# Trainium2 block kernel: the first feed-forward product is turned round, x stays fp32 up to its transposes, and the order of all engines is new

## The chip, the cores and the metric

One Trainium2 chip, all eight of its cores, one launch. A core has a matrix engine (PE), a vector engine (DVE), a scalar engine (ACT), GpSimd (POOL) and a queue engine for transfers (SP); each works through its own instructions in order, and semaphores order them against each other. The metric is the device time of the slowest core, in microseconds.

## What is computed

Four images of 64 x 64 tokens. A token stage makes 256 channels of 64, an attention block and a feed-forward block (FFN) follow, each on normalised input and each added to its input:

```python
y = depthwise_conv3x3(x) + conv_b;  y = y @ proj_w.T + proj_b            # 64 -> 256
h = gelu(y);  h = h * rsqrt(mean(h*h) + 1e-4) * norm_w
q, k, v = heads(ln(h) @ Wq + bq), ...                                    # 16 heads of 16
q = softmax(q, -1);  k = softmax(k, -1)                                  # over a head's 16 channels
context = k^T v;  a = (q @ context) / (q * k.sum(tokens)).sum() + q
h = h + a @ Wo + bo
f = layer_norm(ln(h), ln1_g, ln1_b) @ ternary(w1).T + b1                 # 256 -> 1024
f = layer_norm(gelu(f), ln2_g, ln2_b) @ ternary(w2).T + b2               # 1024 -> 256
h = h + f
```

`ternary` rounds weights to -a, 0, a, with a the mean magnitude.

## The kernel before

**Tiling.** Two cores share an image. Both compute the keys of the whole image, each computes the output of its own half, 2048 tokens. Tokens go in eight groups a of four tiles of 128 (`GA = 8`, `T = 4`): two tiles of the own half, two of the other. The halves' channels lie on partitions 0-63 and 64-127, so `project(a, j)` (line 304) multiplies all 128 partitions with a weight matrix whose other half is zero.

**First stage, per group a.** `convolve`: nine taps of an fp32 convolution, some on PE with diagonal matrices that ACT makes (`diagonal`), the rest on DVE. `project`, `gelu_y` and `square_y` on ACT, `weigh` on POOL, statistics on DVE, `norm_z` on ACT gives x = `xn`, fp32. DVE casts it to `x_hi` (`high_x`, line 1466), POOL subtracts to get `x_lo` (`low_x`, 1172). PE transposes both (319), ACT copies them to `xT_hi`, `xT_lo` (796), and `logits` (341) makes three f16 products out of them. `top`, `shift` (DVE), `exps` (ACT), `head_sums`, `invert_sums` (DVE) and `normalise` (POOL) make the keys' softmax in `e_keys`. They are split as well (`high_keys` on ACT, `low_keys_out` on DVE or POOL), and `keys_tokens` (355) adds three f16 products per tile and half into bank psM0. The sum over all groups, M, is taken by `take_m` (DVE, 1552). Units 8 to 11 of logits are the queries.

**Second stage, per group m of four own tiles (`GB_ = 4`).** `transpose_m`, `context`, `heads_only` turn M into the heads' contexts. `transpose_q`, `attend`, `invert_den`, `divide`, `add_q`, `transpose_y`, `output_product`, `add_h` give h2. `stats_h2` to `mean_h2` and `norm_h2` (ACT; DVE for the last group) normalise it, `transpose_x2`, `high_x2`, `low_x2` split it. `up(m, c)` (486): chunk c of 128 hidden channels is on partitions, 512 tokens are streamed, ACT's `gelu_g` (853) adds the bias per partition and leaves g channel-major. `high_g` (860) and `low_g` (1631) split it for `down` (496). The norm over the 1024 hidden channels needs sums over partitions: DVE adds the chunks (`add_gelu`, 1641), ACT squares them (866), POOL adds the squares (`add_square`, 1226), PE reduces over partitions (`token_sums`, 516). `scale_out` and `center_out` (DVE) finish four tiles, SP stores them.

**Order.** There is no scheduler at run time. Each engine's function ends in a list of calls written out by hand, and PSUM banks are shared by name: psP for projections and `up`, psX for transposes, psK for logits and attention, psM for the convolution, M and `down`. At the start ACT's queue issues the loads of the constants and weights, SP's the image slices and, after a wait, the FFN weights.

## Time and profile before

| | us |
|---|---|
| median of the timed runs | 266.35 |
| lowest, highest | 266.01, 266.62 |
| span of the profiled execution, slowest core (3) | 262.2 |
| spans of the eight cores | 257.2 to 262.2 |
| busy in that span: PE, DVE, ACT, POOL | 215.2, 221.1, 173.0, 181.8 |
| share of the chain that ended last: DVE, PE, ACT, POOL | 32%, 29%, 13%, 13% |

The profile is of one execution, on its slowest core. Its own time is its span and the launch around it, of which it shows only the span. Busy time of PE counts the union of its matmuls, their drained tails included, so a closely packed stream of them is costed here by the distance of their starts. "x_hi", "late" and "e_keys" in rows are memory names that several tiles share; the line tells them apart.

### The profile page before, as it was taken

The page shows a single profiled execution, that of the slowest core. Times are in us where ns is not written, and L with a number is a line of the kernel's source. Part 1 is how long each engine was busy: PE and PEld are TensorE (multiplying, and loading weights), DVE is VectorE, ACT ScalarE, POOL GpSimd, SP SyncE. Part 2 cuts the span into 40 slices and gives each one's busy share as a digit, 9 for nine tenths or more (in the row PEclk, how much of TensorE's full clock was granted, in tenths as well). Part 3 has the DMA queues.
Part 4 walks back from the last instruction along what each step waited for, and adds up shares of the span by engine and source line. Part 5 has one row for each costly group of instructions (what it writes and reads, how often), then busy time and mean ns, then how long its engine had stood idle before and what let it go on. Part 6 is the DMA issues. An engine that isn't in the chain of part 4 may idle for free.

```text
span 262.2 us, 4396 instructions; the slowest of 8 cores (257.2 to 262.2 us)
## 1 busy us (share of the span) xinstructions
PE 215.2 (82%) x1482; PEld 159.9 (61%) x1482; DVE 221.1 (84%) x462; ACT 173.0 (66%) x313; POOL 181.8 (69%) x161
## 2 busy tenths in 40 slices
PE   0597978877598789986799879899998998698791
PEld 0373645656386678965678547766877566554580
DVE  3445999999999889979989799996898799769965
ACT  0723699989999789631133899967856685567600
POOL 5015698969999989991498559997558738726610
PEclk9999999999799999999999999989999899979957
DMA  7947000000000000000000000000101010000022
GB/s 152 195 183 289 1 4 0 0 4 0 0 4 1 0 2 0 2 0 0 2 0 4 0 0 2 0 1 2 40 0 44 0 40 35 10 0 0 0 83 81
DMA packets 4107, 7.75 MB, mean 30 GB/s; under 512 B 498, under 2 KB 2548, under 8 KB 3828
## 3 DMA queue, kind: packets, MB, share of 16 engines
q1 hardware_dynamic: 3216, 5.61, 6.9%
q10 hardware_dynamic: 868, 1.86, 2.8%
q8 instruction: 12, 0.20, 0.3%
q14 instruction: 11, 0.09, 0.1%
HBM read 5.36 MB, written 2.10 MB: 28 GB/s over the span
## 4 chain that ended last, share of the span: by engine, by line
DVE 32%; PE 29%; ACT 13%; POOL 13%; issue 9%; ACTq 3%; DVEq 0%; POOLq 0%
PE psP L486 6%; PE psM L290 4%; PE psM L496 4%; DVE late L1641 4%; POOL e_keys L1182 4%; DVE e_keys L1631 3%; POOL k_lo L1187 2%; DVE conv L1434 2%; DVE stA L1442 2%; PE psK L457 2%; PE psP L516 2%; DVE late L1514 2%; ACT late L853 2%; DVE sm L1493 2%; POOL smA L1152 2%
## 5 line engine op out<-in xcount | busy, mean ns | idle before, releaser
L1226 POOL TENSOR_TENSOR late<-late,e_keys 128x512 f32<-128x512 f32 x23 | 33.7, 1465 | 17.4 <-ACT e_keys L866 15.9
L853 ACT ACTIVATE late<-psP,b1c,gelu_scale 128x512 f32<-128x512 f32 x32 | 24.5, 776 | 17.3 <-PE psP L486 12.9
L496 PE MATMUL psM<-w2T,x_lo 128*128 128x256 f16 x128 | 32.2, 291 | 2.2 <-DVE e_keys L1631 2.2
L496 PE MATMUL psM<-w2T,e_keys 128*128 128x256 f16 x128 | 32.2, 291 | 0.0
L1631 DVE SCALAR_TENSOR_TENSOR e_keys<-late,g2c,x_lo 128x512 f16<-128x512 f32 x32 | 28.1, 885 | 2.1 <-ACT x_lo L860 2.1
L341 PE MATMUL psK<-wqk_hi,xT_hi 128*128 128x256 f16 x80 | 22.4, 280 | 5.3 <-DVE e_keys L1483 4.9
L290 PE MATMUL psM<-xpad,q_all 128*128 128x256 f32 (+1 forms) x36 | 15.3, 554 | 11.2 <-ACT q_all L761 9.7
L1641 DVE TENSOR_TENSOR late<-late 128x512 f32<-128x512 f32 x24 | 21.8, 906 | 1.4 <-ACT late L853 1.4
L341 PE MATMUL psK<-wqk_hi,xT_lo 128*128 128x256 f16 x80 | 22.4, 280 | 0.0
L341 PE MATMUL psK<-wqk_lo,xT_hi 128*128 128x256 f16 x80 | 22.4, 280 | 0.0
L1147 POOL TENSOR_TENSOR z_own<-y,bc 128x512 f32<-128x512 f32 x8 | 11.3, 1407 | 14.9 <-ACT y L774 14.9
L860 ACT ACTIVATE x_lo<-late,g2c 128x512 f16<-128x512 f32 x29 | 20.5, 716 | 1.1 <-PE psM L496 0.8
L304 PE MATMUL psP<-proj,conv 128*128 128x256 f32 x64 | 18.2, 409 | 2.6 <-ACT psP L782 1.8
L1172 POOL TENSOR_TENSOR x_lo<-xn,x_hi 128x1020 f16<-128x1020 f32 x8 | 18.3, 2290 | 2.6 <-DVE x_hi L1466 2.6
L486 PE MATMUL psP<-xn,w1T 128*128 128x512 f16 x64 | 18.4, 427 | 1.5 <-DVE xn L1618 0.8
L1202 POOL TENSOR_TENSOR x_lo<-x_lo,q_all 128x512 f32<-128x512 f32 x8 | 11.0, 1374 | 12.3 <-DVE x_lo L1577 12.3
L866 ACT ACTIVATE e_keys<-late 128x512 f32<-128x512 f32 x32 | 19.1, 624 | 0.3
L496 PEld LDWEIGHTS psM<-w2T,x_lo 128*128 128x128 f16 x128 | 13.6, 106 | 6.9 <-DVE e_keys L1631 3.3
L1182 POOL TENSOR_TENSOR e_keys<-e_keys,rs 128x512 f32<-128x512 f32 x16 | 17.5, 1112 | 0.2 <-DVE rs L1500 0.2
L486 PE MATMUL psP<-x_hi,w1T 128*128 128x512 f16 x64 | 17.1, 401 | 0.2 <-ACT late L853 0.2
L1434 DVE SCALAR_TENSOR_TENSOR conv<-xpad,cols,conv 128x512 f32<-128x512 f32 (+1 forms) x23 | 16.7, 727 | 0.5
L457 PE MATMUL psK<-wo,x_hi 128*128 128x256 f32 x64 | 16.2, 384 | 0.7 <-ACT x_hi L829 0.7
(196 smaller groups left out, 646.1 us busy)
## 6 DMA issues: line engine op xcount, KB each, us to landing
late<-in_w SPq DMA_DIRECT2D x2, 1024.0 KB, 7.9
out<-y SPq DMA_DIRECT2D x6, 256.0 KB, 2.1
xpad<-in_x SPq DMA_DIRECT2D x3, 264.0 KB, 11.6
late<-in_wqk ACTq DMA_DIRECT2D x1, 512.0 KB, 11.9
out<-y SPq DMA_DIRECT2D x4, 128.0 KB, 1.8
bc<-in_bc ACTq DMA_DIRECT2D x1, 384.0 KB, 11.4
late<-in_last ACTq DMA_DIRECT2D x1, 384.0 KB, 13.5
xpad<-in_x SPq DMA_DIRECT2D x1, 330.0 KB, 3.4
```

The lines of the kernel that those rows point to most:

```text
L290: ins = mm(psM[1][:, 0:rows * W].rearrange("p (r w) -> p r w", w=W), diag[:, k, :], xpad[:, first + dy:first + dy + rows, dx:dx + W], star ...
L341: ins = mm(dst, xa[:, a, h, tok], wa[:, h, w], start=(u == 0 and k == 0), stop=(k == len(parts) - 1), skip_group_check=True)
L457: mm(psK[j][:, u * D:(u + 1) * D], yT[:, h, t * P:(t + 1) * P], wo[:, h, :], start=(u == 0 and h == 0), stop=False, skip_group_check=True)
L486: ins = mm(ps[:], w1T[:, h, c * P:(c + 1) * P], xa[:, h, :], start=(k == 0), stop=(k == len(parts) - 1))
L496: ins = mm(psM[t // 2][:, (t % 2) * D:(t % 2 + 1) * D], ga[:, c % HB, t * P:(t + 1) * P], w2T[:, c, :], start=(c == 0 and t % 2 == 0 and g ...
L853: fn(g[:, c % GB, :], psP[c % 2][:], ACT.Gelu, scale=gelu_scale[:], bias=b1c[:, c:c + 1]).then_inc(S["g_done"], 1)
L860: fn(g_hi[:, c % HB, :], g[:, c % GB, :], ACT.Copy, scale=g2c[:, c:c + 1]).then_inc(S["ghi_done"], 1)
L1182: tt(e, e, r, ALU.mult).then_inc(done, 1)
L1226: tt(s12[:, 1, :], s12[:, 1, :], sq[:, c % SB, :], ALU.add).then_inc(S["sum_done"], 1)
L1434: stt(acc, win, cols[:, TAPS + k:TAPS + k + 1], acc, ALU.mult, ALU.add).then_inc(S["conv_step"], 1)
L1631: stt(g_lo[:, c % HB, :], g[:, c % GB, :], g2c[:, c:c + 1], g_hi[:, c % HB, :], ALU.mult, ALU.subtract).then_inc(S["glo_done"], 1)
L1641: tt(s12[:, 0, :], s12[:, 0, :], g[:, c % GB, :], ALU.add).then_inc(S["s1_done"], 1)
```

## The change

**FFN.** `up(m, s)` now holds 128 tokens of x2 as the stationary side and streams 512 hidden channels: g has tokens on partitions. ACT's accumulators then give the sums of g and of its squares as a by-product. The bias b1 can't be per partition any more; it is added by a fifth product from rows (`b1_rows`), prepared by `fold_b1`, `add_b1`, `high_b1`, `low_b1`. `down` still needs channels on partitions, so g is transposed in fp32 by `transpose_g`, and `high_g`, `low_g` read PSUM. `add_gelu`, `add_square`, `token_sums` and `stats_g` go; the small statistics and `norm_h2` are on POOL. **x.** It stays fp32 (`xs`), is transposed in fp32, and ACT and DVE split the transposed bank (`take_xT`, `low_xT`). **Keys.** `keys_tokens` is one fp32 product of `e_keys` and `xs` in place of three f16 ones. **Projections** use 64 partitions each. **Weights:** one comparison less, the ternary difference reads fp32. **Loads** are all on SP's queue. **Order:** every list is new, and each PE step takes as arguments the semaphore and count that free its bank.

The diff, cut to its core:

```diff
-                sp.wait_ge(S["wqk_in"], 32)
-                sp.dma_start(w1n, w1_in.rearrange("p h n -> p (h n)")).then_inc(S["w12_in"], 16)
-                sp.dma_start(w2n, w2_in.rearrange("p c d -> p (c d)")).then_inc(S["w12_in"], 16)
+                def load(dst, src, done):
+                    sp.dma_start(dst, src).then_inc(S[done], 16)
+
+                def load_x(i):
+                    first = XCH[i - 1] if i else 0
+                    load(xpad[:, first:XCH[i], :], x[:, first:XCH[i], :], f"x_in{i}")
...
+                load(cols[:], cols_in, "cols_in")
+                load_x(0)
+                load(proj[:], proj_in, "proj_in")
+                load(brow[0:1, :], rows_in_, "rows_in")
+                load_x(1)
+                load(norm_bc, broadcast(0), "norm_in")
+                load_x(2)
+                load(wqk_n, wqk_in, "wqk_in")
+                load(w_last, last_in.to_broadcast([P, 3 * D]), "wqk_in")
+                load_x(3)
+                load(wv[:], wv_in, "wvo_in")
+                load(wo[:], wo_in, "wvo_in")
+                for part in (0, 32):
+                    load(bo_bc[part:part + 1, :], bc_in[:, D:2 * D], "bo_in")
+                load(b2_bc, broadcast(2), "b2_in")
+                for part in B1ROWS:
+                    load(b1f[part:part + 1, :], b1_in, "b1_in")
+                load(w1n, w1_in.rearrange("p h n -> p (h n)"), "w12_in")
+                load(w2n, w2_in.rearrange("p c d -> p (c d)"), "w12_in")
...
-                def project(a, j):
...
+                def project(a, free0, count0, free1, count1):
...
                     for u in range(2):
                         token = (2 * (a % 2) + u) * P
-                        mm(psP[j][:, u * D:(u + 1) * D], conv[:, a // 2 % 2, token:token + P], proj[:, j, :], start=(u == 0), stop=False,
-                           skip_group_check=True)
+                        for j in range(2):
+                            part = slice(j * C, (j + 1) * C)
+                            mm(psP[j][:, u * D:(u + 1) * D], conv[part, a // 2 % 2, token:token + P], proj[part, :], start=(u == 0), stop=False,
+                               skip_group_check=True)
...
-                def keys_tokens(a, n):
...
+                def keys_tokens(a, j):
+
+                    pe.wait_ge(S["k_done"], 2 * a + j + 1)
+                    for t in (2 * j, 2 * j + 1):
                         for h in range(KH):
-                            ins = mm(psM[0][:, h * D:(h + 1) * D], ka[:, a % KR, t, h * P:(h + 1) * P], xa[:, a % XR, t, :],
-                                     start=(a == 0 and n == 0 and t == 0 and h == 0), stop=(a == GA - 1 and n == 2 and t == T - 1), skip_group_check=True)
-                    if n == 2:
-                        ins.then_inc(S["m_done"], 1)
-
...
-                def up(m, c):
-                    if c == 0:
+                def up(m, s, free, count):
+                    half, t = divmod(s, T)
...
-                    parts = [(h, xa) for h in range(KH) for xa in (x2T_hi[m % 2], x2T_lo[m % 2])]
-                    for k, (h, xa) in enumerate(parts):
-                        ins = mm(ps[:], w1T[:, h, c * P:(c + 1) * P], xa[:, h, :], start=(k == 0), stop=(k == len(parts) - 1))
-                    ins.then_inc(S["f1_done"], 1)
+                    need(pe, S[free], count)
+                    ps = psP[s % 2]
+                    n = slice(half * HALF, (half + 1) * HALF)
+                    for k, h in enumerate(range(KH)):
+                        for xa in (x2T_hi[m % 2], x2T_lo[m % 2]):
+                            mm(ps[:], xa[:, h, t * P:(t + 1) * P], w1T[:, h, n], start=(k == 0 and xa is x2T_hi[m % 2]), stop=False)
+                    mm(ps[:], unit_rows[:], b1_rows[:, n], start=False, stop=True).then_inc(S["f1_done"], 1)
+
+                def transpose_g(m, c, free, count):
+                    pe.wait_ge(S["g_done"], 2 * T * m + (T if c < NC // 2 else 2 * T))
+                    need(pe, S[free], count)
+                    for t in range(T):
+                        ins = tr(psX[c % 2][:, t * P:(t + 1) * P], g[m % 2][:, t, c * P:(c + 1) * P], ident[:])
+                    ins.then_inc(S["gT_done"], 1)
...
-                def token_sums(m, i):
-
-                    if i == 0:
...
-                        for k, part in enumerate(parts):
-                            ins = mm(psP[1][:, i * T + t:i * T + t + 1], part[:, t * P:(t + 1) * P], ones[:, 0:1], start=(k == 0), stop=(k == len(parts) - 1))
-                    if i == 1:
-                        ins.then_inc(S["st_done"], 1)
...
-                def take_xT(a, i):
-                    act.wait_ge(S["xT_done"], 2 * a + i + 1)
-                    fn((xT_hi, xT_lo)[i][:, a, :, :], psX16[i].rearrange("p (h n) -> p h n", h=KH), ACT.Copy).then_inc(S["xT_out"], 1)
+                def take_xT(a, h):
+                    act.wait_ge(S["xT_done"], 2 * a + h + 1)
+                    fn(xT_hi[:, a, h, :], psX[h][:], ACT.Copy).then_inc(S["xThi_done"], 1)
...
-                def high_keys(i, j):
-                    need(act, S["m_done"], i - KR + 1)
-                    act.wait_ge(S["k_done"], 2 * i + j + 1)
-                    fn(k_hi[:, i % KR, 2 * j:2 * j + 2, :], e_keys[:, i % ER, 2 * j:2 * j + 2, :], ACT.Copy).then_inc(S["khi_done"], 1)
 
...
-                def gelu_g(m, c):
-                    act.wait_ge(S["f1_done"], NC * m + c + 1)
...
-                    need(act, S["glo_done"], NC * m + last + 1)
-                    need(act, S["s1_done"], 7 * m + (max(last, 1) if last >= 0 else last + 1))
-                    need(act, S["sq_done"], NC * m + last + 1)
-                    fn(g[:, c % GB, :], psP[c % 2][:], ACT.Gelu, scale=gelu_scale[:], bias=b1c[:, c:c + 1]).then_inc(S["g_done"], 1)
...
+                def gelu_g(m, s):
+                    half, t = divmod(s, T)
+                    act.wait_ge(S["f1_done"], 2 * T * m + s + 1)
...
+                    need(act, S["sum_done"], m)
+                    if s == 0:
+                        need(act, S["gT_done"], NC * (m - 1))
+                    fn(g[m % 2][:, t, half * HALF:(half + 1) * HALF], psP[s % 2][:], ACT.Gelu, scale=gelu_scale[:],
+                       accum_out=gsum[:, half, t:t + 1]).then_inc(S["g_done"], 1)
...
+                def square_g(m, s):
...
+                    fn(gjunk[:, s % 2, :], g[m % 2][:, t, half * HALF:(half + 1) * HALF], ACT.Square,
+                       accum_out=gsum[:, 2 + half, t:t + 1]).then_inc(S["sq_done"], 1)
...
                 def high_g(m, c):
-                    if vector_high(m, c):
-                        return
...
-                    fn(g_hi[:, c % HB, :], g[:, c % GB, :], ACT.Copy, scale=g2c[:, c:c + 1]).then_inc(S["ghi_done"], 1)
...
-                    fn(sq[:, c % SB, :], g[:, c % GB, :], ACT.Square).then_inc(S["sq_done"], 1)
...
-                def low_x(a):
-                    pool.wait_ge(S["xhi_done"], a + 1)
-                    tt(x_lo[:, a % XR, :, 0:D - 1], xn[:, a % 2, :, 0:D - 1], x_hi[:, a % XR, :, 0:D - 1], ALU.subtract).then_inc(S["xlo_done"], 1)
...
-                def low_keys_out(i, j):
-                    pool.wait_ge(S["khi_done"], 2 * i + j + 1)
-                    part = slice(2 * j, 2 * j + 2)
-                    tt(k_lo[:, i % KR, part, :], e_keys[:, i % ER, part, :], k_hi[:, i % KR, part, :], ALU.subtract).then_inc(S["klo_pool"], 1)
...
-                def add_square(m, c):
-                    pool.wait_ge(S["sq_done"], NC * m + c + 1)
...
-                        tt(s12[:, 1, :], s12[:, 1, :], sq[:, c % SB, :], ALU.add).then_inc(S["sum_done"], 1)
+                def norm_h2(m, t):
...
+                        pool.wait_ge(S["shiftB_done"], m + 1)
+                        pool.wait_ge(S["h2_done"], 2 * m + 2)
+                    ins = nc.gpsimd.tensor_scalar(x2[:, t, :], h2[:, t, :], smB[:, 1, t:t + 1], smB[:, 3, t:t + 1], ALU.mult, ALU.add)
...
+                def add_sums(m):
+                    pool.wait_ge(S["sq_done"], 2 * T * (m + 1))
+                    need(pool, S["u_done"], T * m)
+                    tt(smF[:, 0:2, :], gsum[:, 0::2, :], gsum[:, 1::2, :], ALU.add).then_inc(S["sum_done"], 1)
+
+                def means_g(m):
+                    pool.wait_ge(S["sum_done"], m + 1)
+                    nc.gpsimd.tensor_scalar(smF[:, 0, :], smF[:, 0, :], -1.0 / HID, None, ALU.mult)
...
-                def high_x(a):
-                    dve.wait_ge(S["xn_done"], a + 1)
-                    need(dve, S["m_done"], a - XR + 1)
-                    copy(x_hi[:, a % XR, :, 0:D - 1], xn[:, a % 2, :, 0:D - 1]).then_inc(S["xhi_done"], 1)
+                def low_xT(a, h):
+                    dve.wait_ge(S["xThi_done"], 2 * a + h + 1)
+                    tt(xT_lo[:, a, h, :], psX[h][:], xT_hi[:, a, h, :], ALU.subtract).then_inc(S["xTlo_done"], 1)
...
-                def low_keys_out(i, j):
-                    dve.wait_ge(S["khi_done"], 2 * i + j + 1)
-                    part = slice(2 * j, 2 * j + 2)
-                    tt(k_lo[:, i % KR, part, :], e_keys[:, i % ER, part, :], k_hi[:, i % KR, part, :], ALU.subtract).then_inc(S["klo_dve"], 1)
...
-                def over(i):
-                    need(dve, S["w16_done"], i)
-                    ts(over16, (w1n, w2n)[i], tern[:, i, 1:2], 0.5, ALU.mult, ALU.is_gt).then_inc(S["compared"], 1)
...
                 def ternary(i):
-                    dve.wait_ge(S["compared"], 2 * i + 2)
-                    tt((w1T, w2T)[i][:].rearrange("p a b -> p (a b)"), over16, under16, ALU.subtract).then_inc(S["w16_done"], 1)
+                    dve.wait_ge(S["compared"], i + 1)
+                    stt((w1T, w2T)[i][:].rearrange("p a b -> p (a b)"), (w1n, w2n)[i], tern[:, i, 3:4], under16[i], ALU.is_gt,
+                        ALU.subtract).then_inc(S["w16_done"], 1)
...
                 def low_g(m, c):
...
-                    stt(g_lo[:, c % HB, :], g[:, c % GB, :], g2c[:, c:c + 1], g_hi[:, c % HB, :], ALU.mult,
+                    dve.wait_ge(S["ghi_done"], NC * m + c + 1)
+                    stt(g_lo[:, c % HB, :], psX[c % 2][:], g2c[:, c:c + 1], g_hi[:, c % HB, :], ALU.mult,
...
-                def add_gelu(m, c):
...
-                        tt(s12[:, 0, :], s12[:, 0, :], g[:, c % GB, :], ALU.add).then_inc(S["s1_done"], 1)
...
+                def center_out(m, t):
+                    dve.wait_ge(S["means_done"], m + 1)
+                    dve.wait_ge(S["f2_done"], NC * m + NC)
+                    stt(g[m % 2][:, t, 0:D], g2w_bc[:], smF[:, 0, t:t + 1], psM[t // 2][:, (t % 2) * D:(t % 2 + 1) * D],
+                        ALU.mult, ALU.add).then_inc(S["u_done"], 1)
 
                 def scale_out(m, t):
+                    dve.wait_ge(S["u_done"], T * m + t + 1)
                     dve.wait_ge(S["coef_done"], m + 1)
-                    dve.wait_ge(S["f2_done"], NC * m + NC)
                     dve.wait_ge(S["res_done"], m + 1)
-                    stt(res[m % 2][:, t, :], psM[t // 2][:, (t % 2) * D:(t % 2 + 1) * D], smF[:, 4, t:t + 1], res[m % 2][:, t, :],
-                        ALU.mult, ALU.add).then_inc(S["u_done"], 1)
-
-                def center_out(m, t):
-                    dve.wait_ge(S["u_done"], T * m + t + 1)
-                    stt(res[m % 2][:, t, :], g2w_bc[:], smF[:, 5, t:t + 1], res[m % 2][:, t, :], ALU.mult, ALU.add).then_inc(S["fin_done"], 1)
+                    stt(res[m % 2][:, t, :], g[m % 2][:, t, 0:D], smF[:, 4, t:t + 1], res[m % 2][:, t, :],
+                        ALU.mult, ALU.add).then_inc(S["fin_done"], 1)
```

On ACT, at the start of its list: in `late<-in_wqk` and `late<-in_last` the name late is the buffer that later holds g; `q_all` is where the diagonals lie. Before:

```order
L869 DMA cols<-in_cols 128x38
L871 DMA late<-in_rows 1x256 x2
L872 DMA bc<-in_bc 128x768
L873 DMA late<-in_wqk 128x1024
L874 DMA late<-in_last 128x768
L875 DMA wv<-in_wv 128x512
L876 DMA wo<-in_wo 128x512
L761 ACT_TABLE_LOAD
L761 ACTIVATE q_all<-ident,cols 128x128 x2
L755 ACTIVATE bias_cols<-cols 128x1 x2
L761 ACTIVATE q_all<-ident,cols 128x128 x6
```

After:

```order
L722 ACT_TABLE_LOAD
L722 ACTIVATE q_all<-ident,cols 128x128 x9
L716 ACTIVATE bias_cols<-cols 64x1 x2
L730 ACTIVATE conv<-psM 128x256
L735 ACT_TABLE_LOAD
L735 ACTIVATE y<-psP 128x512 x2
```

The loads have left ACT's queue, and all nine diagonals stand together at its head.

On DVE, around `take_m` (conv<-psM 128x512): mx and q_all<-psK,mx are `top` and `shift`, sm is `head_sums`, rs is `invert_sums`. Before:

```order
L1483 TENSOR_TENSOR q_all<-psK,mx 128x512
L1493 TENSOR_REDUCE sm<-q_all 128x64
L1500 RECIPROCAL rs<-sm 128x64
L1514 TENSOR_SCALAR late<-late,tern 128x2048
L1552 TENSOR_SCALAR conv<-psM 128x512
L1517 TENSOR_SCALAR late<-late,tern 128x2048
L1557 TENSOR_SCALAR kv<-mask,conv 128x8 x2
L1521 TENSOR_TENSOR w1T<-late 128x2048
L1564 TENSOR_TENSOR kv<-psX,mask 128x128 x2
L1514 TENSOR_SCALAR late<-late,tern 128x2048
```

After:

```order
L1413 TENSOR_TENSOR q_all<-psK,mx 128x512
L1443 SCALAR_TENSOR_TENSOR w2T<-late,tern 128x2048
L1405 TENSOR_REDUCE mx<-psK 128x32 x2
L1413 TENSOR_TENSOR q_all<-psK,mx 128x512
L1418 TENSOR_REDUCE sm<-q_all 128x64
L1481 TENSOR_SCALAR conv<-psM 128x512
L1413 TENSOR_TENSOR q_all<-psK,mx 128x512
L1425 RECIPROCAL rs<-sm 128x64
L1405 TENSOR_REDUCE mx<-psK 128x32
```

The ternary weights and the logits of unit 9 have moved ahead of `take_m`.

On PE, in the FFN of the last groups: psM is `down`, psP is `up`. Before:

```order
L486 MATMUL psP<-xn,w1T 128x512 x4
L496 MATMUL psM<-w2T,x_lo 128x256
L496 MATMUL psM<-w2T,e_keys 128x256
...
L516 MATMUL psP<-ones,late 128x1 x5
L516 MATMUL psP<-ones,e_keys 128x1
```

After:

```order
L467 MATMUL psM<-w2T,e_keys 128x256
L457 MATMUL psX<-ident,late 128x128 x4
L450 MATMUL psP<-w1T,xs 128x512 x4
L451 MATMUL psP<-b_rows,unit_rows 128x512
L457 MATMUL psX<-ident,late 128x128 x4
L467 MATMUL psM<-w2T,xs 128x256
```

Four transposes and a bias product have come in for each chunk; the one-column sums are gone.

## Rows read from the trace of the kernel before

**Rows 1.** The page's first part: busy us (share of the span) xinstructions.

```profile
PE 215.2 (82%) x1482; PEld 159.9 (61%) x1482; DVE 221.1 (84%) x462; ACT 173.0 (66%) x313; POOL 181.8 (69%) x161
```

**Rows 2.** Stretches: length, busy us (x) of PE, PEld, DVE, ACT, POOL, clock, DMA, GB/s.

```profile
0.00:23.65 23.65, 13.98 (x40) 9.12 (x40) 8.62 (x24) 8.88 (x24) 6.73 (x28) 1.00 0.76 206
23.65:120.75 97.10, 78.53 (x634) 61.28 (x634) 91.99 (x196) 78.78 (x153) 87.16 (x69) 0.98 0.02 6
120.75:147.50 26.75, 23.90 (x190) 19.81 (x191) 24.18 (x50) 9.20 (x15) 16.96 (x15) 1.00 0.01 2
147.50:256.60 109.10, 98.75 (x620) 69.66 (x618) 92.98 (x187) 76.12 (x121) 70.91 (x51) 0.92 0.05 15
256.60:262.20 5.60, 0.00 (x0) 0.00 (x0) 3.33 (x8) 0.00 (x0) 0.00 (x0) 0.80 0.27 95
```

**Rows 3.** Timeline of the start: start us, us, engine line op out<-in [idle before <-releaser].

```profile
4.49 0.12 POOL L1262 MEMSET smF<- 128x24 f32 x1
...
7.82 1.28 ACT L761 ACT_TABLE_LOAD   x1 [7.82 <-issue]
...
9.67 1.19 PE L290 MATMUL psM<-xpad,q_all 128*128 128x256 f32 x2 [9.67 <-ACT q_all L761]
...
24.36 0.75 DVE L1429 SCALAR_TENSOR_TENSOR conv<-xpad,cols,psM 128x512 f32<-128x512 f32 x1
```

**Rows 4.** DVE groups by form: xcount, busy us, mean ns, idle before and releaser.

```profile
L1631 DVE SCALAR_TENSOR_TENSOR e_keys<-late,g2c,x_lo 128x512 f16<-128x512 f32 x32 | 28.1, 885 | 2.1 <-ACT x_lo L860 2.1
L1641 DVE TENSOR_TENSOR late<-late 128x512 f32<-128x512 f32 x24 | 21.8, 906 | 1.4 <-ACT late L853 1.4
...
L1489 DVE TENSOR_TENSOR k_lo<-e_keys,k_hi 128x512 f16<-128x512 f32 x8 | 6.6, 819 | 0.0
...
L1466 DVE CAST x_hi<-xn 128x1020 f16<-128x1020 f32 x8 | 6.0, 748 | 0.9 <-ACT xn L790 0.9
...
L1618 DVE SCALAR_TENSOR_TENSOR xn<-psX,g1c,xn 128x512 f16<-128x512 f32 x4 | 3.0, 747 | 1.4 <-ACT xn L843 1.4
...
L1695 DVE SCALAR_TENSOR_TENSOR wqk_lo<-late,wqk_hi 128x1024 f16<-128x1024 f32 x1 | 1.2, 1214 | 0.0
```

**Rows 5.** Timeline of DVE on either side of take_m.

```profile
116.09 4.04 DVE L1514 TENSOR_SCALAR late<-late,tern 128x2048 f16<-128x2048 f32 x1
...
120.66 1.27 DVE L1517 TENSOR_SCALAR late<-late,tern 128x2048 f16<-128x2048 f32 x1
```

**Rows 6.** Pieces of the chain that ended last: start us, us, engine, tile, line, xinstructions.

```profile
121.45 1.31 PE psM L341 x12
...
136.02 0.87 PE psK L457 x4
...
181.77 0.87 PE psX L446 x8
182.64 1.73 PE psP L486 x8
```

**Rows 7.** PE group by form: the f16 transposes of x_hi; those of x_lo are equal.

```profile
L319 PE MATMUL psX<-ident,x_hi 128*128 128x128 f16 x64 | 4.9, 219 | 1.5 <-DVE x_hi L1466 1.0 <-ACT xT_hi L796 0.5
```

**Rows 8.** PE's busy time in line 516 (token_sums) alone, columns as in rows 2.

```profile
0.00:262.20 262.20, 9.45 (x72) 0.96 0.10 30
```

**Rows 9.** Stretches of PE alone: length, busy (x), granted clock, DMA share, GB/s.

```profile
203.00:206.00 3.00, 3.00 (x11) 0.60 0.00 0
...
230.00:233.00 3.00, 3.00 (x10) 0.55 0.00 0
```

**Rows 10.** Timeline of PE ahead of 203 us.

```profile
200.29 1.84 PE L516 MATMUL psP<-ones,late 128*128 128x1 f32 x16
```

**Rows 11.** ACT and POOL groups by form, columns as in rows 4.

```profile
L853 ACT ACTIVATE late<-psP,b1c,gelu_scale 128x512 f32<-128x512 f32 x32 | 24.5, 776 | 17.3 <-PE psP L486 12.9 <-issue 2.3 <-DVE e_keys L1631 1.8
...
L1226 POOL TENSOR_TENSOR late<-late,e_keys 128x512 f32<-128x512 f32 x23 | 33.7, 1465 | 17.4 <-ACT e_keys L866 15.9
...
L1197 POOL TENSOR_TENSOR wv<-wv,late 128x256 f32<-128x256 f32 x1 | 0.7, 726 | 0.0
```

1592 lines of the change are left out of this document (716 added, 876 removed).

## The prediction

> **What bounds the kernel now.** I read the shares of the whole span first: DVE 221.1 and PE 215.2 us of 262.2, ACT 173.0, POOL 181.8 [rows 1]. No engine is full, so I read the stretches next [rows 2]. The kernel has three of them. Up to 23.65 us it starts: PE does nothing until 9.67. From there to 120.75, where `take_m` has the summed keys product, DVE is busy 92.0 of 97.1 us, POOL 87.2, PE only 78.5. From 120.75 to the last matmul at 256.6 PE is busy 23.9 + 98.75 = 122.65 of 135.85 us (13.2 idle) and DVE 117.2. Then DVE scales the last rows and the last transfer lands, 5.6 us. So the first stretch is DVE's with POOL behind it, the second is PE's with DVE close behind. I cost the change for each. Sums go against the profiled span, 262.2 us; the median of the timed runs, 266.35, lies 4.15 us above it, and I add that at the end.
>
> **The start.** ACT's first table load begins at 7.82 because its own queue was issuing eight loads; the constants of POOL are ready at 4.6 (the last one starts at 4.49); PE's first product waits for ACT's diagonal until 9.67 [rows 3]. With all loads on SP's queue, ACT can make the first diagonal at about 4.7 and PE starts near 5.3, 4.4 us earlier. The list of PE work up to the taps of block 2 is the same as before, 14 us long (13.98 busy up to 23.65 [rows 2]); it now has no bias product between the taps while the clock is still low, for which I take 0.9 us off. DVE's `convolve(2, 0)`, at 24.36 [rows 3], so starts near 18.4. SP's queue pays for it: 19 loads now stand in it one behind another. POOL's `centre_weights(0)`, now ahead of `weigh(0, 0)`, waits for the ninth of them. I take nothing for that, since `weigh(0, 0)` waits for the first gelu anyway; the bound is the whole gain lost (a rival below).
>
> **DVE up to `take_m`.** Removed in the stretch: `high_x` 6.0 us, `low_keys_out` 6.6 [rows 4], and `over(0)`, which took 4.04 right ahead of `take_m` [rows 5]: 16.6. Added: 16 `low_xT`. The trace has no such operation; the nearest is `low_x2`, which also subtracts a f16 tile from 512 PSUM columns, 0.75 [rows 4], so 12.0. Both `ternary` now read fp32: 2048 columns at the rate of `split_weights` (1.21 for 1024 [rows 4]), 2 x 2.4 = 4.9; both `under`, 2 x 1.3 [rows 5], stand ahead of M now, as do two `top` and one `shift` of unit 9 less one reciprocal, 1.7, and `split_out_bias` and the first statistics, 2.3, which before had run while DVE waited at the start. Small ones 0.4. Sum +7.3. One thing goes down by itself: `low_g` from SBUF has a mean of 0.885 where the same operation from PSUM takes 0.747 [rows 4]; operations with two SBUF inputs are held up, and POOL is the likely one to hold them. POOL sheds `low_x` and its `low_keys_out`, so I take 2 us off (0 to 4). DVE: 18.4 + 92.0 + 7.3 - 2.0 = 115.7 if never idle. It was idle 5.1 in this stretch; with POOL and ACT relieved I take 3.6. M is then at 119.3 against 120.75: **-1.4**. Bounds: 116 (hardly a wait) and 124 (waits as before, `ternary` twice as slow).
>
> **PE up to `take_m`.** A 256-column f16 product is 0.109 us (12 in 1.31); an fp32 one is two instructions, four of these 0.87 [rows 6]. `keys_tokens` goes from 192 x 0.109 = 20.9 to 64 x 0.435 = 27.8, **+6.9**. The 64 fp32 transposes at 0.109 (8 in 0.87), 7.0, replace 128 f16 ones of 9.7 busy (64 have 4.9 [rows 7]), at best -2.7, taken as 0. Two logits halves of unit 9 come ahead of M, +2.6. So 92.5 + 9.5 = 102 us from 5.3: PE could be at M at 107, and DVE hides all of it. If DVE did not, this is 12 us of cover. The 64-row projections can at best halve 13.9 us (32 x 0.435), hidden in the same way, so I value them at 0.
>
> **PE after M, the term that decides.** Up products: 32 bias products of 512 columns at 0.216 (8 in 1.73 [rows 6]), +6.9. `transpose_g`: 128 x 0.109 = +13.9. `token_sums` gone: -9.4 [rows 8]. `fold_b1` in place of `fold_vectors`: 8 x 0.216 less what it replaces, +1.2. Unit 9's logits gone ahead: -2.6. Together +10.0, so 132.65 us of work in place of 122.65. It is given back in two ways. First the clock: over 109.1 us it was 0.92, 8.7 us lost, in falls to its lower level the mean granted clock being 0.60 in the stretch from 203 and 0.55 in that from 230 [rows 9], 1.2 GHz for most of it. Ahead of the first stand the one-column sums of group 0 at 200.3 [rows 10], ahead of the second transposes with PE partly waiting. 1.8 of the 8.7 stands in the sums' own time; of the other 6.9 I take 4.0 back, since the one-column sums are gone and the list is denser (0 to 6.9). Second, the waits. DVE loses `add_gelu` (21.8 and 3.0), the small statistics (7), four `norm_h2` and three `high_g` (5), the comparisons behind M (6), and 4.5 of `low_g` [rows 4], and gains some 4 for the new biases: 120 (all three stretches behind M [rows 2]) becomes some 77 of 136 us. ACT's gelu drops its bias and gains an accumulator, taken at the same 0.78 [rows 11], squares the same, and ACT loses `norm_h2` and five table loads: some 90. POOL loses 23 `add_square` at 1.47 and four more; it gains 16 `norm_h2` of 256 columns. The trace has no such operation on POOL; I take the 0.73 of its subtraction of 256 columns, with 1.47, its dearest of 512 columns, as the upper end [rows 11]. That is 11.7 in all and 2.9 on the path of group 0, where PE has `output_product(1, 0)` to cover it. So nothing but PE is near full, and of 13.2 idle I keep 7.0: 4 around M and group 0, where the chain M, transposes, context, heads, attention is as long as before, 3 later. 132.65 - 4.0 + 7.0 = 135.65 against 135.85: **-0.2**. The tail keeps its eight DVE operations and the transfer, 5.6.
>
> **Sum.** 262.2 - 1.4 - 0.2 = 260.5 (rounded), and with 4.15 **264.7 us**, 0.6% faster: large savings on DVE and POOL, nearly all paid out again by PE.
>
> **The rivals.** (1) The new round trip costs as much as DVE's load did. Each of 32 `transpose_g` must find its bank free: PE, then `high_g` on ACT, then `low_g` on DVE (0.11 x 4 + 0.68 + 0.75 and the hand-overs, over 2 us for a bank, two banks), and PE works in order, so everything behind it waits. For it: all transposes of this kernel already share the two psX banks. Against it: two banks give one chunk per 1.1 us, and PE has 2.4 us of work per chunk. If PE keeps its 13.2 idle, +6.2: **270.9**. It ends slower than before from 0.05 us of extra wait per chunk (1.7 / 32).
> (2) The clock. It falls where PE has little to stream [rows 9, 10], and the change puts 128 fp32 transposes into this stretch, each waiting for a bank. If nothing is regained and three more falls of 1.4 come, +8.2: 272.9. The Trainium skill, page "TensorE: Matmul & The Clock Gate", Part 4, states that a transpose does not count as work that raises the clock; if that held here, this would be the case to expect, and no row of this trace isolates it.
> (3) The start gains nothing, because the one queue brings the image slices later than two did: DVE starts at 24.4 as before, +5.9, 270.6.
> (4) PE all but full: M at 116, waits of 3.5 after it, the whole clock regained: 116 + 125.75 + 3.5 + 5.6 = 250.9, time **255.0**. For it: behind M no other engine is above 70% busy. The same page, Part 3, has matmuls on different row groups run at once; then the pairs of a projection (8 rounds) overlap, and M could come at 116 more easily. No run here shows it yet.
>
> **How the numbers follow.** The forecast 0.48 (own range 260.5 to 268.5), rival 4 0.22, rival 1 0.19, rival 2 0.06, rival 3 0.05. The range 256 to 272 leaves out about a quarter of rival 4, the end of rival 2, and what is past the bounds of M. A measurement of this kernel tells about 0.2% from no change, 265.8 to 266.9. Of the forecast's 0.48, 0.31 are faster, 0.08 the same, 0.09 slower; rival 4 is faster, the others slower: 0.53, 0.08, 0.39.
>
> **What would show it.** M (`take_m`'s end) at 119.3; DVE's `convolve(2, 0)` at 18.4; DVE full between them. Keys products 27.8 us. PE 128 to 129 us busy behind M with some 7 idle; DVE's sum 175 to 180 us, POOL's 130 to 140. Rival 1 shows as PE waiting for `low_g` at line 457; rival 2 as a clock under 0.90 behind M; rival 3 as DVE waiting for x_in at its start. The prediction is wrong if `norm_h2` on POOL takes well over 1 us, or if DVE is not what sets M.

## The result, and the profile after

The kernel after takes 252.98 us in the median (252.06 to 253.67) against 266.49 before: the ratio is 0.9485, 95% interval 0.9451 to 0.9519, so 5.1% faster. I had forecast 264.7 us, 0.6% faster, with a range down to 256.0. The time lies below the range. Two later comparisons gave 0.9493 and 0.9491. Executions in which the cores of one die ran at a lower clock, and took longer for it, are left out here and in all that follows.

The profiled execution of after took 252.29 us; its slowest core (4) has a span of 250.6. The page's first part, which answers to [rows 1]:

```profile
PE 220.9 (88%) x1434; PEld 165.7 (66%) x1434; DVE 184.6 (74%) x405; ACT 153.2 (61%) x350; POOL 126.3 (50%) x160
```

DVE lost 36.5 us of busy time, POOL 55.5, ACT 19.8, and PE gained 5.7. The stretches, with the columns of [rows 2], are cut at DVE's first operation of block 2, at the end of `take_m` and at the last matmul:

```profile
0.00:20.03 20.03, 12.36 (x40) 7.72 (x40) 5.82 (x17) 8.47 (x24) 6.98 (x28) 1.00 0.79 255
20.03:119.68 99.65, 85.71 (x539) 65.41 (x540) 95.88 (x210) 60.97 (x136) 65.45 (x59) 0.95 0.00 1
119.68:244.96 125.28, 122.79 (x858) 92.62 (x855) 79.64 (x173) 83.80 (x191) 53.87 (x74) 1.00 0.04 14
244.96:250.60 5.64, 0.00 (x0) 0.00 (x0) 3.24 (x8) 0.00 (x0) 0.00 (x0) 0.79 0.28 93
```

Read the third line. `take_m` ends at 119.68, 0.4 us from where I had put it. Behind it PE is busy 122.79 of 125.28 us: 2.5 us idle, and the granted clock is 1.00 throughout, where before it was 0.92 over the longest stretch. I had 135.65 us there. The tail is as before.

The start, in the timeline (columns as in [rows 3]):

```profile
4.73 0.20 POOL L1196 MEMSET sel<- 2x128 f32 x1
...
5.00 1.28 ACT L722 ACT_TABLE_LOAD   x1 [5.00 <-POOL sel L1196]
6.30 2.74 ACT L722 ACTIVATE q_all<-ident,cols 128x128 f32<-128x128 f32 x9
...
7.52 5.86 PE L283 MATMUL psM<-xpad,q_all 128*128 128x256 f32 x14 [7.52 <-DMA xpad<-in_x]
...
20.03 0.75 DVE L1361 SCALAR_TENSOR_TENSOR conv<-xpad,cols,psM 128x512 f32<-128x512 f32 x1 [4.06 <-PE psM L283]
```

The loads have left ACT, yet its table load still stands ahead of the first diagonal, and on this core PE then waits for the image. On the seven others PE starts at 6.85, and DVE's first operation of block 2 lies between 18.3 and 19.6 us. `take_m` itself:

```profile
118.99 0.69 DVE L1481 TENSOR_SCALAR conv<-psM 128x512 f32<-128x512 f32 x1 [1.08 <-PE psM L337]
```

DVE waited 1.08 us for the last keys product. So PE ended last there, not DVE as I had said. Groups by form that answer to [rows 4, 7, 11]: `low_g`, `low_xT`, both `ternary`, `norm_h2` on POOL, the keys products and `transpose_g`:

```profile
L1544 DVE SCALAR_TENSOR_TENSOR e_keys<-psX,g2c,xs 128x512 f16<-128x512 f32 x32 | 23.8, 748 | 23.9 <-ACT xs L821 23.7
...
L1397 DVE TENSOR_TENSOR xT_lo<-psX,xT_hi 128x512 f16<-128x512 f32 x16 | 10.7, 666 | 0.1
...
L1443 DVE SCALAR_TENSOR_TENSOR w1T<-late,tern 128x2048 f16<-128x2048 f32 x1 | 3.1, 3111 | 0.0
...
L1443 DVE SCALAR_TENSOR_TENSOR w2T<-late,tern 128x2048 f16<-128x2048 f32 x1 | 2.8, 2820 | 0.0
```

```profile
L1135 POOL TENSOR_SCALAR xs<-xs,smB 128x256 f32<-128x256 f32 x16 | 9.8, 619 | 0.7 <-issue 0.3 <-PE psX L437 0.2
```

```profile
L337 PE MATMUL psM<-xs,e_keys 128*128 128x256 f32 x128 | 30.4, 384 | 1.7 <-POOL e_keys L1098 1.7
...
L457 PE MATMUL psX<-ident,late 128*128 128x128 f32 x128 | 19.1, 273 | 0.0
```

Four pieces of the chain that ended last (start us, us, engine, tile, line, instructions) give the prices of the new PE work:

```profile
175.89 0.54 PE psX L457 x4
176.42 0.86 PE psP L450 x4
177.28 0.22 PE psP L451
177.50 0.44 PE psX L457 x4
```

A chunk's four transposes cost 0.44 us (0.54 in one of the two pieces) and a bias product 0.22, the prices from [rows 6]. One by one the new instructions were sized rightly; what surrounds them was not. PE's waits behind `take_m`, first before, then after (engine, tile, line, who released it: us in total, times, longest):

```profile
PE psX L394 <- DVE conv L1552: 2.4, 1, 2.4
PE psM L496 <- DVE e_keys L1631: 2.2, 3, 0.8
PE psK L434 <- ACT x_hi L823: 2.1, 3, 1.0
PE psX L446 <- POOL x_lo L1202: 2.0, 2, 1.2
PE psX L470 <- DVE xn L1612: 1.9, 1, 1.9
```

```profile
PE psK L407 <- DVE kv L1486: 1.3, 1, 1.3
PE psX L437 <- POOL xs L1135: 0.9, 2, 0.4
PE psP L368 <- DVE b1f L1465: 0.2, 1, 0.2
```

Before there were eleven such entries, after there are three, and none of them is at line 457, `transpose_g`, where rival 1 would have shown.

### The profile page after: what moved, and what is told of

It reads as the page before. It is cut to its first block and busy times, and to the rows that moved or that the text cites. A ratio compares the mean times of both kernels' runs of the same rounds, so it can differ in the third digit from the quotient of the medians.

```text
span 250.6 us, 4229 instructions; the slowest of 8 cores (248.0 to 250.6 us)
## 1 busy us (share of the span) xinstructions
PE 220.9 (88%) x1434; PEld 165.7 (66%) x1434; DVE 184.6 (74%) x405; ACT 153.2 (61%) x350; POOL 126.3 (50%) x160
## 5 line engine op out<-in xcount | busy, mean ns | idle before, releaser
L1544 DVE SCALAR_TENSOR_TENSOR e_keys<-psX,g2c,xs 128x512 f16<-128x512 f32 x32 | 23.8, 748 | 23.9 <-ACT xs L821 23.7
L450 PE MATMUL psP<-w1T,xs 128*128 128x512 f16 x128 | 32.9, 379 | 0.0
L337 PE MATMUL psM<-xs,e_keys 128*128 128x256 f32 x128 | 30.4, 384 | 1.7 <-POOL e_keys L1098 1.7
L467 PE MATMUL psM<-w2T,xs 128*128 128x256 f16 x128 | 29.5, 273 | 0.0
L337 PEld LDWEIGHTS psM<-xs,e_keys 128*128 128x128 f32 x128 | 23.3, 190 | 6.4 <-POOL e_keys L1098 3.7
L821 ACT ACTIVATE xs<-psX,g2c 128x512 f16<-128x512 f32 x32 | 21.7, 683 | 7.0 <-PE psX L457 7.0
L808 ACT ACTIVATE late<-psP,gelu_scale 128x512 f32<-128x512 f32 x32 | 21.8, 683 | 6.4 <-PE psP L451 6.2
L1098 POOL TENSOR_TENSOR e_keys<-e_keys,rs 128x512 f32<-128x512 f32 x16 | 19.6, 1240 | 10.0 <-DVE rs L1425 10.0
L815 ACT ACTIVATE gjunk<-late 128x512 f16<-128x512 f32 x32 | 20.0, 626 | 0.2
L457 PE MATMUL psX<-ident,late 128*128 128x128 f32 x128 | 19.1, 273 | 0.0
L450 PEld LDWEIGHTS psP<-w1T,xs 128*128 128x128 f16 x128 | 12.4, 98 | 10.0 <-DVE xs L1539 0.2
L1128 POOL TENSOR_TENSOR y<-xs,bc 128x1024 f32<-128x1024 f32 x4 | 9.4, 2358 | 18.4 <-DMA out<-y 18.3
L1405 DVE TENSOR_REDUCE mx<-psK 128x32 f32<-128x512 f32 x24 | 16.0, 671 | 2.2 <-PE psK L328 2.2
## 6 DMA issues: line engine op xcount, KB each, us to landing
out<-y SPq DMA_DIRECT2D x6, 256.0 KB, 2.1
```

The lines of the kernel that those rows point to most:

```text
L337: ins = mm(psM[0][:, h * D:(h + 1) * D], e_keys[:, a % ER, t, h * P:(h + 1) * P], xs[:, a % XR, t, :], start=(a == 0 and t == 0 and h == 0 ...
L450: mm(ps[:], xa[:, h, t * P:(t + 1) * P], w1T[:, h, n], start=(k == 0 and xa is x2T_hi[m % 2]), stop=False)
L457: ins = tr(psX[c % 2][:, t * P:(t + 1) * P], g[m % 2][:, t, c * P:(c + 1) * P], ident[:])
L467: ins = mm(psM[t // 2][:, (t % 2) * D:(t % 2 + 1) * D], ga[:, c % HB, t * P:(t + 1) * P], w2T[:, c, :], start=(c == 0 and t % 2 == 0 and g ...
L808: fn(g[m % 2][:, t, half * HALF:(half + 1) * HALF], psP[s % 2][:], ACT.Gelu, scale=gelu_scale[:], accum_out=gsum[:, half, t:t + 1]).then_i ...
L815: fn(gjunk[:, s % 2, :], g[m % 2][:, t, half * HALF:(half + 1) * HALF], ACT.Square, accum_out=gsum[:, 2 + half, t:t + 1]).then_inc(S["sq_d ...
```

## Experiments

The runs are of two kinds: the kernel before with parts of the change or with filler, and the kernel after with parts put back or taken out. This table has the medians over the eight cores of each profiled execution: the start of `take_m` (M); the stretch from there to the last matmul with PE's busy and idle time in it; and the clocks. They are good to about 0.1 us. The times are medians, and the ratio is to the kernel before on the same chip, so it is the safer of the two between kernels that were timed on different chips.

| kernel | time us | ratio (interval) | M | behind M | PE busy | idle | clock before M, behind |
|---|---|---|---|---|---|---|---|
| before | 266.5 | 1 | 118.1 | 136.5 | 122.6 | 13.6 | 0.99, 0.940 |
| b_few_sums | 263.59 | 0.9889 (0.9858 to 0.9920) | 120.3 | 133.4 | 115.0 | 18.3 | 0.99, 0.950 |
| b_thin_adds | 259.02 | 0.9711 (0.9654 to 0.9767) | 120.7 | 126.6 | 117.1 | 9.7 | 0.99, 0.965 |
| b_both | 256.61 | 0.9625 (0.9606 to 0.9644) | 121.3 | 123.8 | 109.8 | 14.0 | 0.99, 0.980 |
| b_fill | 265.91 | 0.9993 (0.9957 to 1.0028) | 120.0 | 137.8 | 129.2 | 8.4 | 0.99, 0.970 |
| b_loads | 263.99 | 0.9926 (0.9899 to 0.9954) | 117.5 | 137.4 | 124.3 | 13.2 | 0.99, 0.930 |
| b_all | 256.02 | 0.9626 (0.9592 to 0.9661) | 116.6 | 130.6 | 120.3 | 10.3 | 0.99, 0.990 |
| after | 252.98 | 0.9485 (0.9451 to 0.9519) | 117.5 | 126.0 | 123.5 | 2.5 | 0.965, 1.000 |
| a_sums | 259.89 | 0.9752 (0.9732 to 0.9772) | 117.7 | 133.1 | 130.6 | 2.5 | 0.96, 1.000 |
| a_nobias | 249.66 | 0.9357 (0.9335 to 0.9380) | 118.2 | 122.1 | 118.0 | 4.0 | 0.96, 1.000 |
| a_adds | 277.88 | 1.0408 (1.0366 to 1.0449) | 117.8 | 151.1 | 133.2 | 17.7 | 0.955, 0.930 |
| a_dve | 257.21 | 0.9681 (0.9645 to 0.9717) | 117.1 | 130.4 | 125.1 | 5.2 | 0.96, 1.000 |
| a_rows | 257.51 | 0.9668 (0.9615 to 0.9721) | 120.8 | 126.0 | 123.5 | 2.5 | 0.96, 1.000 |
| a_keys | 251.68 | 0.9454 (0.9413 to 0.9494) | 115.4 | 126.0 | 123.5 | 2.5 | 0.955, 1.000 |
| a_taps | 251.01 | 0.9436 (0.9402 to 0.9470) | 116.5 | 126.0 | 123.5 | 2.5 | 0.97, 1.000 |
| a_eps | 256.39 | 0.9597 (0.9543 to 0.9650) | 119.9 | 126.0 | 123.5 | 2.5 | 0.965, 1.000 |
| a_best | 254.74 | 0.9575 (0.9539 to 0.9612) | 119.9 | 126.0 | 123.5 | 2.5 | 0.96, 1.000 |

### Is it the clock or the waits? The statistics, taken out of before and put back into after

b_few_sums: one product of four columns in place of each four one-column ones.

```diff
-                    for t in range(T):
-                        for k, part in enumerate(parts):
-                            ins = mm(psP[1][:, i * T + t:i * T + t + 1], part[:, t * P:(t + 1) * P], ones[:, 0:1], start=(k == 0), stop=(k == len(parts) - 1))
+                    for k, part in enumerate(parts):
+                        ins = mm(psP[1][:, i * T:(i + 1) * T], part[:, 0:P], ones[:, 0:T], start=(k == 0), stop=(k == len(parts) - 1))
```

> The kernel before, in which the one-column sums are a single product of four columns per sum: 9 calls in place of 36, all of the first tile. It leaves out the sums of three of four tiles. Behind M the change gained 9.9 us where I had 0.2; two theories for the excess. CLOCK: the runs of one-column products pull the granted clock down. Then without them the clock behind M rises from 0.92 to 0.97 or more, and with 7 us of PE time gone the time falls by 9 to 12 us. WAITS: PE still waits for DVE's and POOL's additions ahead of the sums. Then the clock stays near 0.92 to 0.94 and the time falls by 4 to 6 us.

The row behind M, slowest core:

```profile
121.98:256.53 134.55, 116.28 (x754) 83.32 (x754) 120.45 (x238) 85.38 (x136) 88.38 (x65) 0.94 0.03 12
```

PE lost 7.7 us of work (122.64 to 114.97) and gained 4.7 us of waiting (13.6 to 18.3); the clock hardly moved (0.940 to 0.950). The time fell 2.9 us. Both theories had more (9 to 12 and 4 to 6 us): the clock theory is wrong, and the other did not expect that work taken from PE comes back as waiting.

b_thin_adds and b_both: the additions on 128 of 512 columns (in b_thin_adds the 36 products all read the first tile's columns, in b_both there are 9).

```diff
-                        tt(s12[:, 1, :], s12[:, 1, :], sq[:, c % SB, :], ALU.add).then_inc(S["sum_done"], 1)
+                        tt(s12[:, 1, 0:P], s12[:, 1, 0:P], sq[:, c % SB, 0:P], ALU.add).then_inc(S["sum_done"], 1)
...
-                        tt(s12[:, 0, :], s12[:, 0, :], g[:, c % GB, :], ALU.add).then_inc(S["s1_done"], 1)
+                        tt(s12[:, 0, 0:P], s12[:, 0, 0:P], g[:, c % GB, 0:P], ALU.add).then_inc(S["s1_done"], 1)
```

> The kernel before with the additions of g and of its squares on 128 of 512 columns (the sums of three of four tiles are left out), the 36 one-column products as they were. It takes some 17 us off DVE and 25 off POOL behind M. WAITS: PE's idle time of 13.2 us behind M falls to about 7 and low_g loses its slow executions, so 5 to 8 us faster. CLOCK: the one-column products are still there, so the falls of the clock are too, and the time moves by 0 to 3 us.

> The kernel before with both edits: thin additions and 9 products in place of 36 (the sums of three of four tiles are left out). This takes nearly all that the statistics over hidden channels cost, without turning the product round. If the statistics are the whole gain, the time falls by the change's 13.5 us plus the 10 us of new PE work that this kernel does not have, some 20 us, PE's clock behind M 0.98 or more. If the new order or the new orientation matter by themselves, it falls by 8 to 14 us.

The rows behind M of the slowest cores, first b_thin_adds, then b_both:

```profile
122.00:252.44 130.44, 120.81 (x808) 88.66 (x808) 95.34 (x237) 85.15 (x136) 60.82 (x65) 0.93 0.03 11
```

```profile
122.23:248.04 125.81, 111.84 (x754) 81.59 (x754) 96.06 (x236) 85.06 (x136) 59.89 (x65) 0.96 0.03 9
```

Unloading DVE and POOL alone gave 7.4 us (266.39 to 259.02 in this comparison), as the wait theory had it (5 to 8); idle time fell from 13.6 to 9.7 us, not to about 7. The one-column products on top gave only 2.4 us more (259.02 to 256.61). b_both lies inside the 8 to 14 us of its second case: thinning the statistics is worth 10 us in the kernel before, beside the change's 13.5, but this kernel has no new PE work, and PE is idle for 14 us behind M.

a_sums: the 36 one-column products put back into after, ahead of `up` products whose bank they borrow.

```diff
+                    if m > 0 and s < 2 or m == GB_ - 1 and s >= 6:
+                        for k in range(8 if (m, s) == (GB_ - 1, 7) else 4):
+                            mm(ps[:, k:k + 1], ones[:], ones[:, 0:1], start=True, stop=True)
```

> The kernel after with 36 one-column fp32 products put back into PE's list, four ahead of each of the first two up products of groups 1 to 3 and 12 ahead of the last two; they read constants and write a bank that the up product overwrites, so nothing waits for them and the output is the same. CLOCK: the granted clock behind M falls from 1.00 to 0.95 or less and the time grows by 8 to 13 us. WORK ONLY: 72 instructions of about 0.06 us at full clock, +4 to +5 us, clock 1.00. WAITS: as work only.

```profile
119.25:252.36 133.11, 130.63 (x936) 100.94 (x934) 80.39 (x173) 84.48 (x191) 53.99 (x74) 1.00 0.04 13
```

The clock stays at 1.00, so the one-column products do not pull it down here: that step of mine falls. (Most stand in runs of 8 instructions, once in a run of 16, as in [rows 10].) They cost 7.1 us on every core, 0.099 us for each of 72 instructions, more than the 4 to 5 I had.

### Does PE work hide in PE's waits? Filler into before, work out of after

b_fill: four products by a zero matrix ahead of each `down` but a group's first.

```diff
+                    for k in range(4 if c > 0 else 0):
+                        mm(psM[0][:, 0:D], zero16[:], w2T[:, c, :], start=False, stop=False, skip_group_check=True)
                     pe.wait_ge(S["glo_done"], NC * m + c + 1)
```

> The kernel before with four products of 256 columns by a zero matrix ahead of each down but a group's first, 112 in all, 12.2 us of PE; they wait for nothing and add zero to the sums, and the output is the same. COVER: they lie where PE waits for low_g and keep the clock up, so the time grows by 0 to 5 us, the idle time behind M falls to 10 or less and the clock rises from 0.94 to 0.96 or more. PE BOUND: +10 to +12 us.

```profile
120.53:260.60 140.07, 131.64 (x920) 101.20 (x920) 118.07 (x238) 85.58 (x136) 87.68 (x65) 0.95 0.04 12
```

This is the central run. PE got 112 more products, 12.2 us of work, and the time did not move: 0.9993 (0.9957 to 1.0028). The stretch behind M is 1.3 us longer, so about a tenth of the filler shows at most. Idle time fell by 5.2 us and the clock rose from 0.940 to 0.970. Of the 12.2 us, PE's busy time shows 6.6. Some 4 of the other 5.6 are work that now runs at the higher clock (0.03 of 137 us, an estimate); the last 1.5 are not accounted for.

a_nobias: the mirror image, `up` without its bias product.

```diff
-                    mm(ps[:], unit_rows[:], b1_rows[:, n], start=False, stop=True).then_inc(S["f1_done"], 1)
+                    ins.then_inc(S["f1_done"], 1)
```

> The kernel after without the bias product of up (b1 is left out), 32 products of 512 columns, 6.9 us of PE. PE BOUND: the time falls by 6.9 us, 6.0 to 7.2, idle time behind M stays 2.5 us and the clock 1.00. COVER: those products lie in places where PE would otherwise wait for gelu or low_g; the idle time then grows and the time falls by 2 to 5 us, perhaps with a fall of the clock.

```profile
120.31:242.36 122.05, 118.03 (x832) 89.59 (x830) 80.28 (x173) 83.38 (x191) 54.02 (x74) 1.00 0.04 14
```

Work that I priced at 6.9 us is gone, and 3.3 us of time: the ratio goes from 0.9485 to 0.9357, 1.3%. Behind M it is 3.9 us; PE's busy time fell by 5.5 and its idle time rose from 2.5 to 4.0. So even in the kernel after about half of this saving is lost again. Whether half of all the new work was free, this one part of it does not tell.

b_all: before with the loads on SP's queue, the thin statistics and the filler of b_fill, all three.

> The kernel before with three edits at once: loads on SP's queue, the statistics thinned (additions on 128 of 512 columns, 9 products; it leaves out the sums of three of four tiles), and the 112 filler products of 12.2 us. So it has about the loads of the kernel after on all engines, in the old lists and the old orientation. COVER: the filler lies in waits; b_both took 10 us off, the loads 2, the filler gives back 0 to 4, so 254 to 258 us, idle time behind M below 10. NEW LISTS: what is left between this and the kernel after (253) is what the new order is worth, 1 to 5 us. If the filler costs its 12 us, 264 to 267.

> The kernel after again, for the comparison with a_eps and a_best on one chip: 252 to 254 us, M at 117.5, 126.0 us behind it.

The row of b_all behind M:

```profile
117.18:247.82 130.64, 120.42 (x866) 92.20 (x866) 97.27 (x238) 85.43 (x136) 60.79 (x65) 0.99 0.03 11
```

256.02 us, beside 252.43 for the kernel after in the same comparison. b_both had 256.61 without the loads and without the filler; less the loads' 2 us, the 12.2 us of filler cost some 1.4. The old lists still leave 10.3 us idle at this load, the new ones 2.5. What is left to the new lists, the new orientation and the changes to x, keys and projections is the 3.6 us between these two; no run takes these apart.

### Was the relief of DVE and POOL needed?

a_adds puts 28 additions on DVE (one ahead of each `low_g` but a group's first) and 24 on POOL (behind `norm_h2` and `scale_g`); a_dve those on DVE alone.

```diff
+                def add_more(n):
+                    need(dve, S["more_dve"], n)
+                    tt(more[:, 0, :], more[:, 0, :], more[:, 1, :], ALU.add).then_inc(S["more_dve"], 1)
...
                 def low_g(m, c):
+                    if c > 0:
+                        add_more(7 * m + c - 1)
```

> The kernel after with 28 additions of 128 x 512 fp32 put back on DVE, one ahead of each low_g but a group's first, and 24 on POOL, behind norm_h2 and scale_g; they work on the dead image buffer and nothing waits for them. It puts back the load of the removed sums on these engines without their products on PE. RELIEF: if the freed DVE and POOL are what ended PE's waits, PE's idle time behind M grows from 2.5 to 6 us or more and the time by 4 to 8 us. COVER: if PE is simply never short of ready work now, DVE has 80 + 25 of 126 us and the time stays within 1.5 us. The mean of low_g tells about the port: 0.75 us now, towards 0.885 if POOL's additions hold it up.

> The kernel after with the 28 additions on DVE alone (the run with additions on both engines became 25 us slower, with PE waiting 13.7 us for POOL's norm_h2 and add_q). POOL ORDER: the loss came only from additions queued on POOL ahead of norm_h2 and add_q; with DVE's 24 us alone the time grows by less than 2 us, since DVE has 80 of 126 us. DVE RELIEF: DVE's share of the loss is real, +5 us or more.

```profile
119.72:270.72 151.00, 133.33 (x863) 97.88 (x862) 102.45 (x201) 84.26 (x191) 89.88 (x98) 0.93 0.03 11
```

```profile
PE psX L438 <- POOL xs L1136: 8.3, 3, 4.1
PE psX L417 <- POOL xs L1114: 5.4, 1, 5.4
```

```profile
117.83:249.38 131.55, 125.12 (x864) 92.82 (x862) 98.50 (x201) 84.29 (x191) 57.66 (x74) 1.00 0.04 13
```

a_adds is 25 us slower than after. POOL is busy 90 of 151 us, DVE 102: neither is near full. What costs is mostly the place: PE waits 13.7 us for `norm_h2` (line 1136) and `add_q` (line 1114), which stand behind POOL's additions, and with the waits the clock falls to 0.93. DVE's additions alone, 21.5 us in a_dve, cost 4 to 5 us, so neither of the two expectations of under 1.5 or 2 us held: an engine at 98 of 131 us still delays PE.

### The start, and what sets M

b_loads is the kernel before with all loads on SP's queue, in the order of after.

> The kernel before with all loads on SP's queue in the order of the kernel after, ACT's queue free of them. My step put 5 to 6 us of gain at DVE's convolve(2, 0) on this; the kernel after shows 4.3. If the loads are the cause, PE's first product starts near 7.5 in place of 9.7 us and convolve(2, 0) near 21 to 22 in place of 24.4; DVE is full up to M, so M and the end come 1.5 to 3 us earlier. If the start is not what sets the end, the time moves by less than 0.5 us.

2.0 us faster (0.9926), inside the expected 1.5 to 3. In the eight cores of before PE's first product starts between 7.0 and 10.3 us; here at 6.5 or 6.6 in seven of them and at 8.3 in one, and in the kernel after between 6.8 and 7.5. M's median is 117.5, where the four other kernels with the old start (b_few_sums to b_fill) have 120.0 to 121.3 and before itself 118.1. So by the loads alone the time gained some 2 us, and M between 0.6 and 3.8. The kernel after has the same M, 117.5: all the rest of the change, taken together, did not move it.

a_rows gives both products of a projection the same 64 partitions; in it the other half's keys come from the own half's tokens.

```diff
-                            part = slice(j * C, (j + 1) * C)
+                            part = slice(0, C)
```

> The kernel after with both products of a projection pair on partitions 0 to 63 (the other half's tokens are computed from the own half's), so the two can't use different halves of the array. If the halves run side by side now, a group's 8 instructions take 1.9 us in place of 1.13 and PE before M grows by some 6 us; if they don't, nothing changes. On the time: hidden behind DVE, 0 to 0.5 us, where DVE sets M; 1 to 3 us where PE's list does, since take_m waited for PE last.

The same eight instructions, in after and then in a_rows:

```profile
42.74 1.13 PE L299 MATMUL psP<-proj,conv 64*128 64x256 f32 x8
```

```profile
52.41 1.99 PE L299 MATMUL psP<-proj,conv 64*128 64x256 f32 x8
```

1.13 against 1.99 us: the two halves of the array do run side by side. The Trainium skill, page "TensorE: Matmul & The Clock Gate", Part 3, says that of matmuls on different row groups, and here it holds. I had valued it at 0 because DVE would hide it. Its loss costs 4.5 us of time, above the 1 to 3 expected, and moves M by 3.3.

a_keys leaves out every other tile of the keys product:

```diff
-                    for t in (2 * j, 2 * j + 1):
+                    for t in (2 * j,):
```

> The kernel after with the keys product of every other tile left out (the sums over tokens are of half the tokens), 32 of 64 fp32 products, 13.9 us of PE. If PE sets M, M comes earlier by 5 us or more, until DVE's list of statistics and softmax stops it. If DVE sets it, by less than 2 us. Behind M 126 us as before.

PE before M has 10 us less work (96.0 to 85.6 in the medians), and M comes 2.1 us earlier: just above the under 2 expected if DVE sets M, and far from the 5 if PE does. a_taps moves two convolution taps from DVE to PE, `PE_TAPS = (0, 9, 3, 4, 4)`; a_eps moves the small operations `epsilons` from DVE to POOL; a_best has both.

> The kernel after with one tap of each of the last two convolution blocks moved from DVE to PE: 1.5 us off DVE, 1.7 us onto PE, both between 30 and 60 us, where DVE is full and PE is not. DVE SETS M: M comes 1 to 1.5 us earlier and so does the end. PE SETS M (from 100 us on PE is full and take_m waits for it): M moves by under 0.5 us, or back by up to 1 us.

> The kernel after with the small operations epsilons (two of four columns per group; the first took 0.70 us on the mean, up to 1.23, on DVE) moved to POOL, where four columns take 0.2 us: 6.8 us off DVE's list before M, 3.3 us onto POOL. DVE SETS M: M comes 2 to 5 us earlier, the time falls by as much. PE SETS M: less than 1 us. Slower by 1 to 3 us if POOL's waits for the squares hold up its weigh and power steps.

> The kernel after with both edits that unload DVE before M: two taps moved to PE (a_taps) and epsilons on POOL (a_eps). If DVE sets M, the two add up: 1 to 2 us from the taps and 2 to 5 from epsilons, 247 to 250 us. If PE takes over as the bound, no faster than the better of the two.

a_taps takes 251.01 us. It was run again beside the kernel after:

> The kernel after with two taps moved from DVE to PE, once more beside the kernel after on one chip. If the taps help, 250 to 252 us and 1 to 2 us below the kernel after; if the first difference was the chip's, within 0.5 us of it.

> The kernel after, beside a_taps_2 on one chip: 252 to 253 us.

251.58 (0.9436, 0.9407 to 0.9465) against 252.81 (0.9491, 0.9460 to 0.9522); the executions of the one lie between 250.69 and 251.99, those of the other between 252.28 and 253.94. It is 1.2 us faster than the kernel after, and the fastest here that computes everything. a_eps became 4.0 us slower than after in the same comparison (256.39 and 252.43), M 2.7 us later. a_best, with both edits, takes 254.74, 2.3 more than after, where 247 to 250 were expected.

a_eps was to take 6.8 us off DVE, yet DVE's busy time up to `take_m` is 99.8 us in the median of the cores, where after has 101.1: 1.3 us less. The rest went to its neighbours. The taps of 512 columns, in after and in a_eps:

```profile
L1366 DVE SCALAR_TENSOR_TENSOR conv<-xpad,cols,conv 128x512 f32<-128x512 f32 x15 | 12.7, 848 | 0.0
```

```profile
L1379 DVE SCALAR_TENSOR_TENSOR conv<-xpad,cols,conv 128x512 f32<-128x512 f32 x15 | 15.0, 1001 | 0.0
...
L1400 DVE TENSOR_SCALAR smA<-mvA 128x4 f32<-128x4 f32 x8 | 3.3, 411 | 0.0
```

They rose from 0.848 to 1.001 us, and the small operation of line 1400 (1392 in after, 0.158 us) to 0.411. So the 0.70 us of an `epsilons` was mostly not its own: it was DVE being held by POOL's operations (the rows are in the last section), and with it gone the next operation is held.

What made a_eps slower stands in its trace. `epsilons(6)` is now in POOL's list ahead of `normalise` and waits there for ACT's squares. Core 5, columns as in [rows 3]; line 1103 is `normalise`, 337 `keys_tokens`, 1405 `low_xT`:

```profile
81.65 0.19 POOL L1071 TENSOR_SCALAR smA<-ssq 128x4 f32<-128x4 f32 x1 [3.40 <-ACT psP L743]
...
83.29 5.27 PE L337 MATMUL psM<-xs,e_keys 128*128 128x256 f32 x16 [2.53 <-POOL e_keys L1103]
...
89.66 0.69 DVE L1405 TENSOR_TENSOR xT_lo<-psX,xT_hi 128x512 f16<-128x512 f32 x1 [3.55 <-ACT xT_hi L757]
```

POOL waits 3.4 us, so PE waits for the keys; the transposes stand behind the keys product in PE's list, so DVE waits for the transposed x. All eight cores show it: 3.4 us on POOL, 2.5 to 2.7 on PE, 2.0 to 3.7 on DVE. In the kernel after, timed beside it, PE's longest wait for the keys is 0.8 us there, and DVE has no such wait. This is near enough to M's 2.7 us; it is a wait put into a list, not the work that was moved.

As for M itself, 7.5 us more of PE cost 3.3, 10 us less gave 2.1, two taps off DVE about 1. So M is not set by one full engine. I read it as the round trip convolution, gelu, statistics, transposes, logits, softmax, keys, which runs over all four engines and which the lists interlock; a_eps fits that reading, but no run tests it by itself.

## Why the prediction was wrong, point by point

By the sum's own terms, in the profiled execution of after (252.29 us, where I had 264.7):

| term | forecast | measured | difference |
|---|---|---|---|
| end of `take_m` | 119.3 | 119.68 | +0.4 |
| PE's work behind it at full clock (132.65 - 6.9) | 125.75 | 122.79 | -3.0 |
| left of the clock's loss (6.9 - 4.0) | 2.9 | 0.0 | -2.9 |
| PE's idle time behind M | 7.0 | 2.49 | -4.5 |
| tail | 5.55 | 5.64 | +0.1 |
| from span to time | 4.15 | 1.69 | -2.5 |

**M at 119.3** came out, but for other reasons than I gave. DVE's first operation of block 2 started at 20.03, not 18.4: "ACT can make the first diagonal at about 4.7" forgot the 1.28 us of table load that stands in the same group of rows, and on this core the image came last. (Rival 3's +5.9 sets 24.4 against 18.4, where the sum counts DVE's 92.0 us from 23.65; counted like the sum it is +5.25.) PE's keys product ended last ahead of `take_m`, not DVE, and the cover of 12 us that I gave PE was not there: the clock before M fell from 0.99 to 0.965, and a_rows shows that PE work does reach M. That the end came out within 0.4 us is luck. The start's gain is real (b_loads, 2.0 us), so rival 3 is wrong.

**PE's work.** The prices were right (0.44 for four transposes, 0.22 for a bias product), and yet the sum was 3.0 us too high. Work that comes or goes does not move PE's busy time by its price: a_nobias took away 6.9 us of bias products and the busy time fell by 5.5, and b_few_sums took three quarters of the 9.45 us of one-column products, 7.1 us, and it fell by 7.7. If both hold for the whole change they make some 2.2 of the 3.0 (an estimate); the rest stays open.

**The failed step is what the new work gives back**: "of the other 6.9 I take 4.0 back" and "of 13.2 idle I keep 7.0". These two terms make 7.4 of the 12.4 us of error. I priced the idle time as if it were a property of the chain, to be shortened only by unloading DVE, ACT and POOL, and added PE's new work in full on top. The runs show that they are one budget: 12.2 us of work put into before's waits did not change the time (b_fill), 6.9 us taken from after gave 3.3 (a_nobias), 7.7 taken from before gave 2.9 (b_few_sums). The unloading is real beside it (7.4 us in b_thin_adds; put back, 4 to 25 us in a_dve and a_adds). My rival 4 had this half of the truth, PE almost full and the clock whole, with 3.5 us of waits; but I tied it to an M at 116, gave it 0.22, and its 255.0 still carried the 4.15 us. With M at 119.7, its 129.25 us behind M and the measured 1.69 it would be 256.2.

**The clock.** All of it came back, where I took 4.0 of 6.9. Of my two reasons the first is wrong: the one-column products are innocent (a_sums, clock 1.00 with all 36 of them). The second, the denser list, fits. In these kernels a low clock goes with PE waiting: 0.93 behind M with 17.7 us idle (a_adds), 1.00 with 2.5 to 5.2 us. Ahead of M the kernel after shows the same, here its core 4 (columns as in [rows 2]):

```profile
20.00:60.00 40.00, 28.12 (x158) 17.09 (x159) 38.08 (x97) 30.18 (x75) 23.91 (x24) 0.87 0.00 1
60.00:118.00 58.00, 55.91 (x371) 46.93 (x370) 57.11 (x112) 30.82 (x62) 41.58 (x36) 1.00 0.00 1
```

The clock is low where PE waits, and whole where it is nearly full, the fp32 transposes of x included. On the other cores it is 0.81 to 0.91 and then 0.98 to 1.00. It is no simple function of the idle sum, since b_all has 10.3 us idle at 0.99 and b_fill 8.4 at 0.970; where the waits lie may matter, and that was not tried.

**Rival 1**, the bank round trip of `transpose_g`, did not happen: on all eight cores line 457 waits for no engine in after, and has 0.5 to 0.6 us of idle time ahead of it in three gaps. **Rival 2**, the clock falling further: in 125 us with 128 fp32 transposes of g among the products the granted clock stays at 1.00. The Trainium skill, page "TensorE: Matmul & The Clock Gate", Part 4, has a transpose not count as work for the clock; no run here has transposes alone, and mixed with products they cost no clock.

**DVE and POOL.** DVE's sum is 184.6, over the 175 to 180 that I gave; `ternary` on fp32 accounts for 1.0 of it (3.1 and 2.8 us where I had 2.4 each), the rest was not traced. `low_g` came out at 0.748 us as taken, `low_xT` at 0.67 for 0.75, `norm_h2` on POOL at 0.62 for 0.73, and POOL's sum at 126.3, under my 130 to 140.

**From span to time** I added 4.15 us, the median less one profiled span. In each later execution the time is 1.7 to 1.9 us above the longest span, in both kernels. The profiled execution of before was 2.4 us quicker than its median (262.2 of span; others have 262 to 266). One execution's span must not be subtracted from another's time.

## What to carry to other kernels

Where an in-order engine is busy 90% and waits in many small pieces, price its idle time and its new work together: work that is ready fills the waits and keeps the clock up, so adding 12 us may cost nothing and removing 7 may give 3. An orientation that costs the matrix engine more but makes the other engines' chains shorter can win. And unloading an engine is worth what the place in its list is worth, not its busy time: 31 us of additions in front of `norm_h2` on a half-idle POOL cost some 20 us, and small operations that seemed to cost the fullest engine 6.8 us were mostly its being held by POOL: moved away, they freed 1.3 us of it, and one of them made POOL wait 3.4 us ahead of the keys that PE needed, so the kernel became slower.

## What the runs showed of the hardware that I had not expected

ACT's gelu of 512 columns took 0.777 us in the median with the bias per partition and 0.687 without (the smallest and largest apart by 0.05 and 0.03); the accumulator's read behind it, 0.195 us, is an instruction of its own.

`low_g` was held up only while its source was SBUF. The views of its line, before, after, and in a_adds, where POOL's additions run beside it (duration in ns: least/median/most):

```profile
L1631 DVE SCALAR_TENSOR_TENSOR e_keys<-late,g2c,x_lo x32: 723/745/1755, 154.1 to 250.6; 128x512 f16<-128x512 f32 x32
```

```profile
L1544 DVE SCALAR_TENSOR_TENSOR e_keys<-psX,g2c,xs x32: 736/750/752, 166.0 to 243.1; 128x512 f16<-128x512 f32 x32
```

```profile
L1579 DVE SCALAR_TENSOR_TENSOR e_keys<-psX,g2c,xs x32: 736/744/753, 173.1 to 269.2; 128x512 f16<-128x512 f32 x32
```

The median is the same in all three; only with two SBUF inputs are there executions of up to 1.755 us. The Trainium skill, page "SBUF — State Buffer", section "Who interferes with whom", says that a DVE operation with two SBUF inputs contends with GpSimd's reads, and one with a single SBUF input outside the double-port modes doesn't; these rows agree. Even an operation of four columns can be held: the first of the two in `epsilons` on DVE, from 0.13 to 1.23 us. It has a single SBUF input, and no row shows whether it ran in such a mode.

```profile
L1380 DVE TENSOR_SCALAR smA<-ssq x8: 132/768/1230, 23.7 to 82.8; 128x4 f32<-128x4 f32 x8
```

The timeline of one held, beside POOL's, and of one that is not:

```profile
43.74 1.71 POOL L1067 TENSOR_TENSOR z_other<-y,bc 128x512 f32<-128x512 f32 x1
...
44.25 1.23 DVE L1380 TENSOR_SCALAR smA<-ssq 128x4 f32<-128x4 f32 x1
...
52.15 0.16 DVE L1380 TENSOR_SCALAR smA<-ssq 128x4 f32<-128x4 f32 x1
```

The long one ends at 45.48, where POOL's operation ends at 45.45. So it is on all eight cores: of the 64 executions, each that took over 0.2 us started while a POOL operation was running and ended within 0.04 us of that operation's end; each that took 0.12 to 0.16 met none.
